# Where the second half's shared expert step stands among the first half's routed steps, and where its combine weights are turned and copied

## The chip, the cores and the metric

The kernel runs on one core of a Trainium2 chip, as one launch. The metric is the device time in microseconds (us) of one execution; less is better. For the kernel before there are three such times and one profiled execution with its trace.

## What is computed

Attention of 1024 query tokens (4 batches of 256, width 128) over 1601 context rows per batch, a gated residual, a layer norm, and then a mixture of experts with a gated residual. The change touches the second part only:

```python
weights, idx = _gate(x, w_gate)          # 16 experts in 4 groups, best 2 groups, best 4 experts
combine = (one_hot(idx, E) * weights[..., None]).sum(1)
g = silu(einsum('th,efh->tef', x, w1_e))
u = einsum('th,efh->tef', x, w3_e)
routed = einsum('tef,ehf,te->th', g * u, w2_e, combine)
shared = silu(x @ w1_s.T) * (x @ w3_s.T) @ w2_s.T
x = x + tanh(g_ffn[0]) * (routed + shared)
```

`x` is the layer norm of the tokens after attention. All 16 experts are computed for every token, and `combine` (zero for the experts not chosen) weighs them. A hidden width of 64 puts two experts into 128 rows, and the two shared experts fill 128 rows as well.

## The kernel before, in words

Each engine has a program written out by hand, and counting semaphores order the engines among each other. An engine takes its own instructions in the order in which they are written.

The attention part (scores, softmax, weighting) fills the first two thirds. The expert part follows, overlapping its end. Its 1024 tokens are cut in two halves of 512 (`HALVES`), and the hidden rows in `FT` = 9 tiles of 128: 8 routed ones (two experts each) and one shared. That makes 18 steps (`STEPS`), numbered i = 0 to 17: step 0 is the shared tile of the first half, 1 to 8 its routed tiles, step 9 the shared tile of the second half, 10 to 17 its routed tiles. A step passes through these pieces:

- `up(i)` on TensorE (helper `product`, L914 to L916): two products of three matmuls each, with the weights w1 and w3 split in a high and a low part, into the PSUM tiles `h1` and `h3` (rings of three).
- `silu_of(i)` on ScalarE (L529): silu of `h1`. From step 2 on it waits until the gate of step i-2 has read the buffer.
- `gate(i)` on VectorE: silu times `h3`. In a routed step (L810) it writes `gated`; in a shared step (L807) it writes `z` at once.
- `combine(i)` on VectorE (L825), routed steps only: `gated` times `weight[w]`, which holds the combine weights of two experts, spread over the 128 rows by a DMA. It waits for that DMA (`l_weight`) and for `z_hi` and `z_lo` of the step three before.
- `z_high(i)` on ScalarE (L535) rounds `z` to the high part; the loop issues it after `silu_of(i+1)`. `z_low` on GpSimd (L436) takes the remainder. The last two steps (`END_STEPS`) have neither.
- `down(i)` on TensorE, `LAG` = 3 steps behind `up`: matmuls L1066 and L1067 need `z_hi`, L1069 needs `z_lo`; they add into `acc[h]`, a PSUM bank for each half. The last two steps use L1061. `acc[1]` is the bank `ps_m`.

The bank `ps_m` also serves the preparation of the combine weights. The chain for the second half is: `logits(3)` on TensorE, `exp_logits(1)` on ScalarE, `router(1, 0..3)` on VectorE (called after `combine(5)` and `combine(6)`; its last two instructions, L777, write `comb`), `turn_comb(1)` on TensorE (four transposes, L1026, into `ps_m`), `move_comb(1)` on ScalarE (L539, `ps_m` to `combT`), and `weights(1)` on SyncE (eight broadcasting DMAs, L372). `down` of the first step of the second half overwrites `ps_m`, so it waits for `s_combT_sb`.

TensorE's loop at i = 9 issues `up(9)`, `turn_comb(1)`, `down(6)`. ScalarE's loop at i = 9 issues `silu_of(9)`, `move_comb(1)`, `z_high(8)`. `finish(0)` on VectorE (L834) adds the residual of the first half; it comes after `combine(12)` and waits for nine `down` steps. `finish(1)` ends the kernel, with the output DMAs (L380).

Of the kernel before, what the change touches and what calls it, by code (L numbers as in the profile page):

```python
# [55 lines left out]
HALVES = 2  # L56
HTOK = TOKENS // HALVES
HTILES = TILES // HALVES
FT = EXPERTS * HIDDEN // P + 1
WCOLS = FT * P  # L60
STEPS = HALVES * FT
END_STEPS = 2
PIECES = 2
PT_RING = 3
# [3 lines left out]
LAG = 3  # L68

TURN_Y3 = 4  # L70
LOGITS3 = TURN_Y3 + 1
TURN_COMB1 = LOGITS3 + 4
WARM = (8, 2, 1)

ALU = mybir.AluOpType
# [6 lines left out]
def build(nc, x, ctxT, ctxN, ctxTail, wq, wk, wvT, wgT, w1T, w3T, w2T, g_xattn, g_ffn, outT):  # L82
    with ExitStack() as stack:
# [81 lines left out]
        done_keys = cN[:, 0:BATCHES - 1, :].rearrange("p a b -> p (a b)")  # L165
        done_scores = cT_lo[:, :, :].rearrange("p a b -> p (a b)").bitcast(F32)
        done_hi = cT_hi[:, :, :].rearrange("p a b -> p (a b)").bitcast(F32)
        ROUTED = FT - 1
        COPIES = P // EXPERTS
        weight = [done_keys[:, k * BANK:(k + 1) * BANK] for k in range(ROUTED)] \  # L170
            + [done_scores[:, k * BANK:(k + 1) * BANK] for k in range(ROUTED // 2)] \
# [74 lines left out]
        s_down = sem("s_down")  # L246
# [52 lines left out]


        def is_shared(i):
            return i % FT == 0

        def w_tile(i):
            t = FT - 1 if is_shared(i) else i % FT - 1
            return slice(t * P, (t + 1) * P)

        def routed_steps(i):

            return i + 1 - (i // FT + 1)  # L310

        def gate_done(eng, i):

# [129 lines left out]
        def _(act):  # L443
# [125 lines left out]
            first = PAIRS * (BATCHES - 1)  # L569
# [14 lines left out]
            for i in range(2, STEPS):  # L584
                if i == TURN_Y3:
                    move_y(3)
                silu_of(i)
                if i == TURN_COMB1:
                    move_comb(1)
                if i == LOGITS3:  # L590

                    nc.scalar.activation(scrap[:, :], tgates[:, 0:1], ACT.Exp)
                    move_logits(3)
                    exp_logits(1)
                if i - 1 < STEPS - END_STEPS:
                    z_high(i - 1)
# [3 lines left out]
        def _(dve):  # L600
# [227 lines left out]
            def finish(h):  # L828

                w = HTOK // PIECES  # L830
                dve.wait_ge(s_down, STEPS - 1 + PIECES if h == HALVES - 1 else FT * (h + 1))
                for n in range(PIECES):
                    a = h * HTOK + n * w
                    nc.vector.scalar_tensor_tensor(out=out_sb[:, a:a + w], in0=acc[h][:, n * w:(n + 1) * w],  # L834
                                                   scalar=tgates[:, 1:2], in1=x1T[:, a:a + w],
                                                   op0=ALU.mult, op1=ALU.add).then_inc(s_out, 1)
# [56 lines left out]
            for i in range(3, STEPS):  # L893
                gate(i)
                combine(i)
                if i == TURN_Y3 - 1:
                    yT_low(3)
                if i == LOGITS3:
                    router(1, 0)
                    router(1, 1)  # L900
                if i == LOGITS3 + 1:
                    router(1, 2)
                    router(1, 3)
                if i == FT + LAG:
                    finish(0)
            finish(1)

# [2 lines left out]
        def _(pe):  # L910
# [111 lines left out]
            def turn_comb(h):  # L1022
                pe.wait_ge(s_comb, 2 * (h + 1))
                pe.wait_ge(s_logit_sb, BATCHES if h else BATCHES - 1)
                for t in range(HTILES):
                    ins = nc.tensor.transpose(ps_m[:, t * P:(t + 1) * P], comb[:, t, :], ident[:, :])  # L1026
                ins.then_inc(s_combT, 1)

            def up(i):
                h = i // FT  # L1030
                tok = slice(h * HTOK, (h + 1) * HTOK)
                if i == 0:
                    pe.wait_ge(s_exp, NCH * TILES)
                    pe.wait_ge(s_whi, 2)
                    pe.wait_ge(s_wlo, 2)
                    pe.wait_ge(s_yTlo, QT)
                if i == H_RING - 1:
                    pair_moved(pe, PAIRS * BATCHES - 2)
                    pair_moved(pe, PAIRS * BATCHES - 1)
                if i >= H_RING:  # L1040
                    pe.wait_ge(s_silu, i - H_RING + 1)
                product(h1[i % H_RING], (w_hi[:, 0, w_tile(i)], w_lo[:, 0, w_tile(i)],
                                    yT_hi[:, tok], yT_lo[:, tok])).then_inc(s_h1, 1)
                if i >= H_RING:
                    gate_done(pe, i - H_RING)
                product(h3[i % H_RING], (w_hi[:, 1, w_tile(i)], w_lo[:, 1, w_tile(i)],
                                    yT_hi[:, tok], yT_lo[:, tok])).then_inc(s_h3, 1)

            def down(i):
                h = i // FT  # L1050
                if i == 0:
                    pe.wait_ge(s_whi, 3)
                    pe.wait_ge(s_wlo, 3)
                    pe.wait_ge(s_oT, BATCHES)
                if i == FT:
                    pe.wait_ge(s_combT_sb, HALVES)
                first, last = i % FT == 0, i % FT == FT - 1
                if i >= STEPS - END_STEPS:
                    for n, m in enumerate(pieces(i)):
                        pe.wait_ge(s_z, i + n + 1)  # L1060
# [72 lines left out]
            for i in range(3, STEPS + LAG):  # L1133
                if i < STEPS:
                    up(i)
                if i == LOGITS3:
                    logits(3)
                if i == TURN_COMB1:
                    turn_comb(1)
                if i == TURN_Y3:  # L1140
                    turn_y(3)
                down(i - LAG)


# [36 lines left out]
```

## Time and profile before

| what | us |
|---|---|
| median of 3 runs | 121.02 (120.67 to 121.44) |
| profiled execution, its own time | 121.11 |
| its span, first to last instruction | 118.3 |
| outside the span | 2.8 |

Rows of the trace give the start and duration of an instruction or of a run of equal ones, in us from the start of the span. "Idle before" is time in which that engine had nothing to run, and the name behind the arrow is what ended it. PE is TensorE's matmuls, DVE is VectorE, ACT is ScalarE, POOL is GpSimd, SPq the DMAs that SyncE issued. Consecutive matmuls overlap in the records: one of 512 columns is shown with 0.40 us, but the next starts 0.23 us later. Buffers share names: in the expert part the tiles `silu`, `gated` and two of the three `z` are shown as `probs`, the third `z` as `cT`, `h1` and `h3` as `ps_s` or `ps_x`, and the accumulators as `ps_x`. The spread combine weights are `cN`, `cT_lo` or `cT_hi`.

### The profile page before, as it was taken

Reading aid. Unit: us, or ns where it says so; the run is one execution under the profiler, and the core shown is the slowest. Engines: PE = TensorE matmul, PEld = TensorE weight load, DVE = VectorE, ACT = ScalarE, POOL = GpSimd, SP = SyncE. Lnnn points to the kernel's source line nnn. Section 1 sums busy time; section 2 is a strip of 40 time slices with the busy share of each in tenths; the row PEclk is TensorE's granted clock in tenths of the full one; section 3 lists DMA queues with packets and bytes.
Section 4 is the critical chain, followed back from the end, with each engine's and each line's share of the span. In section 5 each row is a group of like instructions: output and inputs, shape, how many; then the busy total and the mean of one; then the engine's idle time right before and its main releaser. Section 6 shows DMA issues by size and latency. Waiting matters only on the chain.

```text
span 118.3 us, 1889 instructions
## 1 busy us (share of the span) xinstructions
PE 107.7 (91%) x568; PEld 91.6 (77%) x568; DVE 90.0 (76%) x255; ACT 65.8 (56%) x144; POOL 49.9 (42%) x42
## 2 busy tenths in 40 slices
PE   5879989999999999999999998997999379999990
PEld 5769977979989889798989887875886348888850
DVE  1578978827849939795699998589999974999742
ACT  4165999577197192746665432349973083746500
POOL 2240821292706606220170203059661368796910
PEclk9999999999999999999999999999999999999999
DMA  3997699970060000000000000399700008995002
GB/s 87 319 387 264 244 419 423 416 286 27 0 202 6 0 0 0 0 0 0 0 6 0 0 3 0 88 203 249 174 1 0 0 0 190 211 242 159 3 3 89
DMA packets 6370, 13.89 MB, mean 117 GB/s; under 512 B 1108, under 2 KB 2776, under 8 KB 6360
## 3 DMA queue, kind: packets, MB, share of 16 engines
q1 hardware_dynamic: 6072, 13.65, 37.4%
q10 hardware_dynamic: 288, 0.13, 0.4%
q8 instruction: 4, 0.07, 0.2%
q14 instruction: 6, 0.05, 0.1%
HBM read 9.06 MB, written 0.52 MB: 81 GB/s over the span
## 4 chain that ended last, share of the span: by engine, by line
PE 51%; DVE 16%; POOL 10%; issue 9%; DMA 6%; ACT 5%; SPq 1%; DVEq 0%; POOLq 0%
PE ps_x L984 11%; POOL z_lo L436 9%; PE ps_x L968 7%; PE ps_s L914 6%; PE ps_s L916 5%; PE ps_s L915 5%; DMA x_sb<-in_x 3%; ACT probs L472 3%; DMA cN<-combT 3%; DVE attn_scale L683 2%; PE ps_x L1069 2%; PE ps_x L916 2%; PE ps_x L915 2%; DVE chunk_max L657 2%; PE ps_x L914 2%
## 5 line engine op out<-in xcount | busy, mean ns | idle before, releaser
L984 PE MATMUL ps_x<-pT,cN 128*128 128x256 f32 (+1 forms) x104 | 26.9, 381 | 0.2
L436 POOL TENSOR_TENSOR z_lo<-probs,z_hi 128x512 fp32r<-128x512 f32 x11 | 17.1, 1559 | 13.4 <-ACT z_hi L535 13.4
L984 PEld LDWEIGHTS ps_x<-pT,cN 128*128 128x128 f32 (+1 forms) x104 | 17.7, 190 | 2.0 <-issue 0.7
L657 DVE TENSOR_REDUCE chunk_max<-ps_s 128x1 f32<-128x800 f32 (+2 forms) x21 | 14.3, 706 | 3.0 <-PE ps_s L916 3.0
L968 PE MATMUL ps_x<-ident,probs 128*128 128x128 f32 (+1 forms) x104 | 16.0, 274 | 0.5 <-ACT probs L472 0.5
L472 ACT ACTIVATE probs<-ps_s,neg_max 128x800 f32<-128x800 f32 (+2 forms) x21 | 14.6, 709 | 2.5 <-DVE neg_max L663 2.4
L395 POOL TENSOR_TENSOR rstd<-vareps,neghalf 128x2 f32<-128x2 f32 (+1 forms) x7 | 5.9, 847 | 23.6 <-DVE vareps L625 23.5
L484 ACT COPY pT<-ps_x 128x512 f32<-128x512 f32 x16 | 9.4, 586 | 11.6 <-PE ps_x L968 11.4
L968 PEld LDWEIGHTS ps_x<-ident,probs 128*128 128x128 f32 (+1 forms) x104 | 12.7, 140 | 3.0 <-ACT probs L472 0.8
L405 POOL TENSOR_TENSOR cT_lo<-cT,cT_hi 128x800 fp32r<-128x800 f32 (+2 forms) x9 | 10.5, 1194 | 10.6 <-ACT cT_hi L452 10.6
L410 POOL TENSOR_TENSOR w_lo<-w_raw,w_hi 128x1152 fp32r<-128x1152 f32 x3 | 7.9, 2641 | 13.4 <-DVE w_hi L652 13.4
L535 ACT CAST z_hi<-probs 128x512 fp32r<-128x512 f32 x11 | 6.8, 621 | 11.7 <-DVE probs L825 11.7
L914 PE MATMUL ps_s<-cT_hi,q_hi 128*128 128x400 f32 (+1 forms) x28 | 11.4, 409 | 0.1
L914 PE MATMUL ps_s<-yT_hi,w_hi 128*128 128x512 f32 x24 | 9.9, 415 | 0.0
L916 PE MATMUL ps_s<-cT_hi,q_lo 128*128 128x400 f32 (+1 forms) x28 | 9.7, 346 | 0.0
L915 PE MATMUL ps_s<-cT_lo,q_hi 128*128 128x400 f32 (+1 forms) x28 | 9.6, 344 | 0.0
L916 PE MATMUL ps_s<-yT_hi,w_lo 128*128 128x512 f32 x24 | 9.5, 395 | 0.0
L915 PE MATMUL ps_s<-yT_lo,w_hi 128*128 128x512 f32 x24 | 9.4, 393 | 0.0
L452 ACT CAST cT_hi<-cT 128x800 fp32r<-128x800 f32 (+2 forms) x12 | 7.0, 645 | 3.8 <-DMA cT<-in_ctxT 3.8
L674 DVE COPY pT<-ps_x 128x512 f32<-128x512 f32 (+1 forms) x12 | 7.0, 597 | 2.4 <-PE ps_x L968 2.3
L436 POOL TENSOR_TENSOR z_lo<-cT,z_hi 128x512 fp32r<-128x512 f32 x5 | 7.9, 1588 | 1.1 <-ACT z_hi L535 1.1
L529 ACT ACTIVATE probs<-ps_s 128x512 f32<-128x512 f32 x12 | 7.2, 598 | 1.8 <-PE ps_s L916 1.8
(131 smaller groups left out, 233.7 us busy)
## 6 DMA issues: line engine op xcount, KB each, us to landing
cN<-in_ctxN SPq DMA_DIRECT2D x4, 768.0 KB
cT<-in_ctxT SPq DMA_DIRECT2D x3, 800.5 KB, 10.5
cN<-combT SPq DMA_DIRECT2D x8, 256.0 KB, 4.9
cT_lo<-combT SPq DMA_DIRECT2D x4, 256.0 KB, 4.2
cT_hi<-combT SPq DMA_DIRECT2D x4, 256.0 KB, 5.0
w_raw<-in_w1T SPq DMA_DIRECT2D x1, 576.0 KB, 10.3
w_raw<-in_w3T SPq DMA_DIRECT2D x1, 576.0 KB, 11.2
w_raw<-in_w2T SPq DMA_DIRECT2D x1, 576.0 KB, 3.7
```

Source lines behind the costliest of these rows:

```text
L405: nc.gpsimd.tensor_tensor(cT_lo[:, b % 2, a:e], cT[:, b % 2, a:e], cT_hi[:, b % 2, a:e].bitcast(F32), ALU.subtract).then_inc(s_cTlo, 1)
L410: nc.gpsimd.tensor_tensor(w_lo[:, k, :], w_raw[:, k % 2, :], w_hi[:, k, :].bitcast(F32), ALU.subtract).then_inc(s_wlo, 1)
L436: nc.gpsimd.tensor_tensor(z_lo[:, k, :], z[i % Z_RING], z_hi[:, k, :].bitcast(F32), ALU.subtract).then_inc(s_zlo, 1)
L472: nc.scalar.activation(probs[:, b % 2, qt, a:e].rearrange("p (k w) -> p k w", k=banks), chunk_scores(s, c), ACT.Exp, bias=neg_max[:, s:s + 1],
L484: nc.scalar.copy(pT[0:r, g % PT_RING, 0:w], ps_t[0:r, g % 2, 0:w]).then_inc(s_pT["act"], 1)
L529: nc.scalar.activation(silu[i % 2][:, m], h1[i % H_RING][:, m], ACT.Silu).then_inc(s_silu, 1)
L657: nc.vector.tensor_reduce(chunk_max[:, s, c:c + 1], chunk_scores(s, c), AX.XY, ALU.max).then_inc(s_cmax, 1)
L914: nc.tensor.matmul(out, lh, rh, start=True, stop=False)
L915: nc.tensor.matmul(out, lh, rl, start=False, stop=False)
L916: return nc.tensor.matmul(out, ll, rh, start=False, stop=True)
L968: ins = nc.tensor.transpose(ps_t[0:rows(t), g % 2, o:o + P], probs[:, b % 2, qt, t * P:t * P + rows(t)], ident[:, :])
L984: ins = nc.tensor.matmul(ps_o[:, 0:SEQ], cN[0:r, b, t * D:(t + 1) * D], pT[0:r, g % PT_RING, n * SEQ:(n + 1) * SEQ], start=(t == 0), stop= ...
```

## The change

The order of the steps is now a list. Step 0 is still the shared tile of the first half and 1 to 6 its first six routed tiles, but step 7 is the shared tile of the second half, and steps 8 and 9 are the last two routed tiles of the first half. Steps 10 to 17 are as before. `turn_comb(1)` now follows `down(6)` on TensorE, where it stood ahead of it. `move_comb(1)` on ScalarE now follows `silu_of(8)` and stands ahead of `z_high(7)`; it stood behind `silu_of(9)`. The router's calls stay where they were. `finish(0)` moves from behind `combine(12)` to behind `combine(13)` and waits for ten `down` steps. `acc[1]` is started by `down(7)`, which therefore carries the wait for `s_combT_sb` that `down(9)` had.

```diff
-STEPS = HALVES * FT
+ROUTED = FT - 1
+SHARED = FT - 1
+SHARED1_AT = 7
+STEP_ORDER = [(0, SHARED)] + [(0, t) for t in range(ROUTED)] + [(1, t) for t in range(ROUTED)]
+STEP_ORDER.insert(SHARED1_AT, (1, SHARED))
+STEPS = len(STEP_ORDER)
+FIRST_STEP = [min(i for i, (k, _) in enumerate(STEP_ORDER) if k == h) for h in range(HALVES)]
+LAST_STEP = [max(i for i, (k, _) in enumerate(STEP_ORDER) if k == h) for h in range(HALVES)]
...
-TURN_COMB1 = LOGITS3 + 4
+TURN_COMB1 = 9
+MOVE_COMB1 = 8
+ROUTER1_AT = {5: (0, 1), 6: (2, 3)}
...
         def is_shared(i):
-            return i % FT == 0
+            return STEP_ORDER[i][1] == SHARED
         def w_tile(i):
-            t = FT - 1 if is_shared(i) else i % FT - 1
+            t = STEP_ORDER[i][1]
...
         def routed_steps(i):
-            return i + 1 - (i // FT + 1)
+            return sum(not is_shared(k) for k in range(i + 1))
...
                 silu_of(i)
-                if i == TURN_COMB1:
+                if i == MOVE_COMB1:
                     move_comb(1)
...
-                dve.wait_ge(s_down, STEPS - 1 + PIECES if h == HALVES - 1 else FT * (h + 1))
+                dve.wait_ge(s_down, STEPS - 1 + PIECES if h == HALVES - 1 else LAST_STEP[h] + 1)
...
-                if i == LOGITS3:
-                    router(1, 0)
-                    router(1, 1)
-                if i == LOGITS3 + 1:
-                    router(1, 2)
-                    router(1, 3)
-                if i == FT + LAG:
+                if i in ROUTER1_AT:
+                    for part in ROUTER1_AT[i]:
+                        router(1, part)
+                if i == LAST_STEP[0] + LAG + 1:
                     finish(0)
...
             def down(i):
-                h = i // FT
+                h = STEP_ORDER[i][0]
...
-                if i == FT:
+                if i == FIRST_STEP[1]:
                     pe.wait_ge(s_combT_sb, HALVES)
-                first, last = i % FT == 0, i % FT == FT - 1
+                first, last = i == FIRST_STEP[h], i == LAST_STEP[h]
...
                 if i == LOGITS3:
                     logits(3)
-                if i == TURN_COMB1:
-                    turn_comb(1)
                 if i == TURN_Y3:
                     turn_y(3)
                 down(i - LAG)
+                if i == TURN_COMB1:
+                    turn_comb(1)
```

The lines of the changed kernel are numbered 5 (TensorE) or 8 (ScalarE and VectorE) higher. On TensorE, from the second product of `up(9)` on, before:

```order
L914 MATMUL ps_s<-yT_hi,w_hi 128x512 [waits s_gated]
L915 MATMUL ps_s<-yT_lo,w_hi 128x512
L916 MATMUL ps_s<-yT_hi,w_lo 128x512
L1026 MATMUL ps_x<-ident,comb 128x128 [waits s_logit_sb,s_comb]
L1026 MATMUL ps_x<-ident,comb 128x128 x3
L1066 MATMUL ps_x<-z_hi,w_hi 128x512 [waits s_zhi]
L1067 MATMUL ps_x<-z_hi,w_lo 128x512
L1069 MATMUL ps_x<-z_lo,w_hi 128x512 [waits s_zlo]
L914 MATMUL ps_s<-yT_hi,w_hi 128x512 [waits s_silu]
L915 MATMUL ps_s<-yT_lo,w_hi 128x512
```

and after the change:

```order
L919 MATMUL ps_s<-yT_hi,w_hi 128x512 [waits s_gated]
L920 MATMUL ps_s<-yT_lo,w_hi 128x512
L921 MATMUL ps_s<-yT_hi,w_lo 128x512
L1071 MATMUL ps_x<-z_hi,w_hi 128x512 [waits s_zhi]
L1072 MATMUL ps_x<-z_hi,w_lo 128x512
L1074 MATMUL ps_x<-z_lo,w_hi 128x512 [waits s_zlo]
L1031 MATMUL ps_x<-ident,comb 128x128 [waits s_logit_sb,s_comb]
L1031 MATMUL ps_x<-ident,comb 128x128 x3
L919 MATMUL ps_s<-yT_hi,w_hi 128x512 [waits s_silu]
L920 MATMUL ps_s<-yT_lo,w_hi 128x512
```

The three matmuls of `down(6)` now stand ahead of the transposes of `comb`. `up(10)` follows both.

On ScalarE, from the silu of step 8 (the row that writes `probs` from `ps_x`) on, before:

```order
L529 ACTIVATE probs<-ps_x 128x512 [waits s_gated,s_h1]
L535 CAST z_hi<-probs 128x512 [waits s_down,s_z]
L529 ACTIVATE probs<-ps_s 128x512 [waits s_gated,s_h1]
L539 COPY combT<-ps_x 128x512 [waits s_combT]
L535 CAST z_hi<-cT 128x512 [waits s_down,s_z]
L529 ACTIVATE probs<-ps_s 128x512 [waits s_gated,s_h1]
L535 CAST z_hi<-probs 128x512 [waits s_down,s_z]
```

and after:

```order
L537 ACTIVATE probs<-ps_x 128x512 [waits s_gated,s_h1]
L547 COPY combT<-ps_x 128x512 [waits s_combT]
L543 CAST z_hi<-probs 128x512 [waits s_down,s_z]
L537 ACTIVATE probs<-ps_s 128x512 [waits s_z,s_h1]
L543 CAST z_hi<-cT 128x512 [waits s_down,s_z]
L537 ACTIVATE probs<-ps_s 128x512 [waits s_gated,s_h1]
L543 CAST z_hi<-probs 128x512 [waits s_down,s_z]
```

The copy of `combT` now stands behind the silu of step 8. The rows behind it are `z_high(7)`, `silu_of(9)` and `z_high(8)`; before, `z_high(7)` and `silu_of(9)` stood ahead of the copy.

On VectorE, from the last instruction of the router on (steps 7, 8 and 9), before:

```order
L777 TENSOR_TENSOR comb<-r_w,r_winv 128x4x64
L810 TENSOR_TENSOR probs<-probs,ps_s 128x512 [waits s_silu,s_h3]
L825 TENSOR_TENSOR probs<-probs,cN 128x512 [waits l_weight6,s_gated,s_zlo,s_zhi]
L810 TENSOR_TENSOR probs<-probs,ps_x 128x512 [waits s_silu,s_h3]
L825 TENSOR_TENSOR cT<-probs,cN 128x512 [waits l_weight7,s_gated,s_zlo,s_zhi]
L807 TENSOR_TENSOR probs<-probs,ps_s 128x512 [waits s_h3,s_silu,s_zlo,s_zhi]
```

and after:

```order
L785 TENSOR_TENSOR comb<-r_w,r_winv 128x4x64
L815 TENSOR_TENSOR probs<-probs,ps_s 128x512 [waits s_h3,s_silu,s_zlo,s_zhi]
L818 TENSOR_TENSOR probs<-probs,ps_x 128x512 [waits s_silu,s_h3]
L833 TENSOR_TENSOR cT<-probs,cN 128x512 [waits l_weight6,s_gated,s_zlo,s_zhi]
L818 TENSOR_TENSOR probs<-probs,ps_s 128x512 [waits s_silu,s_h3]
L833 TENSOR_TENSOR probs<-probs,cN 128x512 [waits l_weight7,s_gated,s_zlo,s_zhi]
```

The product that writes `z` directly (a shared step, one instruction) now comes first, and the two routed steps with two instructions each come behind it.

## Rows read from the trace of the kernel before

**Rows 1.** The page, its first line and part 1 (busy us, share, instructions).
```profile
span 118.3 us, 1889 instructions
...
PE 107.7 (91%) x568; PEld 91.6 (77%) x568; DVE 90.0 (76%) x255; ACT 65.8 (56%) x144; POOL 49.9 (42%) x42
```

**Rows 2.** Busy time by stretch: length, busy us of each engine (instructions), granted clock, DMA.
```profile
91.50:97.60 6.10, 3.36 (x17) 2.40 (x16) 5.15 (x16) 2.92 (x7) 3.07 (x3) 1.00 0.00 0
97.60:113.20 15.60, 15.60 (x67) 12.68 (x68) 12.51 (x20) 8.28 (x16) 12.51 (x8) 1.00 0.65 152
```

**Rows 3.** Waits from 88 us on: who for whom, total us, times, longest.
```profile
PE ps_x L1026 <- DVE comb L777: 2.0, 1, 2.0
...
DVE probs L825 <- DMA cT_lo<-combT: 1.5, 1, 1.5
...
PE ps_x L1069 <- POOL z_lo L436: 0.8, 1, 0.8
```

**Rows 4.** Timeline of TensorE: start, us, line, tiles [idle before <-releaser].
```profile
73.03 0.66 PE L1026 MATMUL ps_x<-ident,comb 128*128 128x128 f32 x4 [0.53 <-DVE comb L777]
...
93.60 0.66 PE L1026 MATMUL ps_x<-ident,comb 128*128 128x128 f32 x4 [1.97 <-DVE comb L777]
94.01 0.48 PE L1066 MATMUL ps_x<-z_hi,w_hi 128*128 128x512 f32 x1
...
94.79 0.40 PE L914 MATMUL ps_s<-yT_hi,w_hi 128*128 128x512 f32 x1
...
96.42 0.39 PE L1067 MATMUL ps_x<-z_hi,w_lo 128*128 128x512 f32 x1
97.58 0.50 PE L1069 MATMUL ps_x<-z_lo,w_hi 128*128 128x512 f32 x1 [0.77 <-POOL z_lo L436]
...
113.00 0.39 PE L1069 MATMUL ps_x<-z_lo,w_hi 128*128 128x512 f32 x1
```

**Rows 5.** Timeline of VectorE.
```profile
93.46 0.68 DVE L810 TENSOR_TENSOR probs<-probs,ps_s 128x512 f32<-128x512 f32 x1
94.28 0.69 DVE L825 TENSOR_TENSOR probs<-probs,cN 128x512 f32<-128x512 f32 x1
94.88 0.68 DVE L810 TENSOR_TENSOR probs<-probs,ps_x 128x512 f32<-128x512 f32 x1
95.70 0.69 DVE L825 TENSOR_TENSOR cT<-probs,cN 128x512 f32<-128x512 f32 x1
...
99.91 0.69 DVE L825 TENSOR_TENSOR probs<-probs,cT_lo 128x512 f32<-128x512 f32 x1 [1.50 <-DMA cT_lo<-combT]
...
103.65 0.86 DVE L834 SCALAR_TENSOR_TENSOR xnT<-ps_x,tgates,x1T 128x256 f32<-128x256 f32 x2
...
105.25 1.45 DVE L825 TENSOR_TENSOR probs<-probs,cT_lo 128x512 f32<-128x512 f32 x1
...
110.78 0.73 DVE L825 TENSOR_TENSOR probs<-probs,cT_hi 128x512 f32<-128x512 f32 x1
```

**Rows 6.** Timeline of ScalarE.
```profile
73.73 0.58 ACT L539 COPY combT<-ps_x 128x512 f32<-128x512 f32 x1 [0.72 <-PE ps_x L1026]
...
95.00 0.62 ACT L535 CAST z_hi<-probs 128x512 fp32r<-128x512 f32 x1 [3.17 <-DVE probs L825]
...
96.02 0.58 ACT L539 COPY combT<-ps_x 128x512 f32<-128x512 f32 x1
96.48 0.63 ACT L535 CAST z_hi<-cT 128x512 fp32r<-128x512 f32 x1
```

**Rows 7.** Timeline of GpSimd.
```profile
91.41 1.26 POOL L436 TENSOR_TENSOR z_lo<-probs,z_hi 128x512 fp32r<-128x512 f32 x1 [2.57 <-ACT z_hi L535]
95.70 1.83 POOL L436 TENSOR_TENSOR z_lo<-probs,z_hi 128x512 fp32r<-128x512 f32 x1 [3.03 <-ACT z_hi L535]
...
110.93 1.74 POOL L436 TENSOR_TENSOR z_lo<-probs,z_hi 128x512 fp32r<-128x512 f32 x1
```

**Rows 8.** Timeline of SyncE's DMA queue.
```profile
96.62 3.08 SPq L372 DMA_DIRECT2D cT_lo<-combT  x4
```

More of the change, by code:

```diff
@@ L167, in build @@
         done_hi = cT_hi[:, :, :].rearrange("p a b -> p (a b)").bitcast(F32)
-        ROUTED = FT - 1
         COPIES = P // EXPERTS
@@ L1049, in down @@
             def down(i):
-                h = i // FT
+                h = STEP_ORDER[i][0]
                 if i == 0:
```

## The prediction, made before the changed kernel was run

> **What bounds the kernel now.** I read the page first, then the table of stretches, then the waits of the last 30 us, and then the timelines of the engines side by side. The page shows TensorE busy for 107.7 of 118.3 us [rows 1]: a change pays where it closes a gap of TensorE, and hardly elsewhere. By stretch, TensorE is busy for 15.60 of the 15.60 us from 97.6 to 113.2, and only for 3.36 of the 6.10 us from 91.5 to 97.6 [rows 2]. That one stretch holds 2.74 us of gaps, and the list of waits names them: 2.0 us for `comb`, the router's result, and 0.8 us for `z_lo` [rows 3]. The third wait in that list, VectorE's 1.5 us for a spread weight, stands beside a TensorE that never stops.
>
> The timeline gives the places. `turn_comb(1)` starts at 93.60, when VectorE's last router instruction is done, after 1.97 us of idling. Behind it, `down(6)` starts at 94.01 and `up(10)` at 94.79. The third matmul of `down(7)` waits for `z_lo(7)` until 97.58, after 0.77 us idle [rows 4]. After that TensorE issues a matmul every 0.23 us: from 97.58 to the L1069 of `down(15)` at 113.00 [rows 4] lie 66 matmuls. A step of nine takes 2.1 us. Whatever is gained at 97.58 reaches the end, as long as no other engine becomes late behind it.
>
> **The change part by part.** No arithmetic is added or taken away: each step has the same instructions, and the table only says which tile a step holds. Up to the router's end VectorE has the same program, so `comb` is ready at 93.54 and the transposes cannot start before 93.60. Step 7 needs the second half's normed tokens in place of the first half's; `logits(3)`, which stands two steps ahead of `up(7)` on TensorE, has waited for them, so this costs nothing.
>
> *`down(6)` ahead of the transposes.* Its three matmuls took 94.79 - 94.01 = 0.78 us behind them [rows 4]. Now they run inside the wait: `z_lo(6)` is done at 91.41 + 1.26 = 92.67 [rows 7], so L1069 starts at about 92.75 and ends well before 93.60. This moves `up(10)` from 94.79 to 94.01 and is worth 0.78 us if what follows keeps up. It doesn't quite: by the earlier start `down(7)` could reach its L1069 at about 95.95, and `z_lo(7)` is the next thing late. So the gain is decided by when `z_lo(7)` comes.
>
> *The chain to `z_lo(7)`.* Transposes start at 93.60. In the first half the copy of `combT` started 73.73 - 73.03 = 0.70 us after the transposes [rows 4, 6], so `move_comb(1)` starts at 94.30. The next instruction on ScalarE came 96.48 - 96.02 = 0.46 us after such a copy [rows 6]: `z_high(7)` starts at 94.76 and ends after 0.63 us, at 95.39. Its `z(7)` is there by then: the shared step needs one VectorE instruction, from 93.46 to 94.14, where the routed one had two, to 94.97 [rows 5]. So the new wait in front of `z_high(7)` costs 0.6 us against what `z(7)` alone would allow, but `z_high(7)` is still 0.24 us earlier than its 95.00 of before [rows 6].
>
> *GpSimd.* `z_lo(7)` took 1.83 us and `z_lo(6)` 1.26 us [rows 7]. The longer one started together with `combine(8)` (95.70 to 96.39) and ended at 97.53, 1.14 us after it. The one at 110.93 ended at 112.67, 1.16 us after the `combine` of 110.78 to 111.51 [rows 5, 7]. The rows read as if the two engines took turns. With `combine(7)` gone, `gate(8)` starts 0.60 us after `gate(7)` and `combine(8)` 0.82 us after that (the spacings of 94.28, 94.88, 95.70 [rows 5]): 94.06 and 94.88 to 95.57. `z_lo(7)` can start at 95.46 and ends at 95.57 + 1.15 = 96.72, or 95.46 + 1.27 = 96.73 without any turn-taking. L1069 of `down(7)` starts at about 96.79 in place of 97.58: 0.79 us gained. If `combine(8)` slipped onto `z_lo(7)` as before, the 1.83 us would apply: 97.29 and 97.35, a gain of 0.23. These are the two ends; I take 0.79, since the two operations are 0.6 us apart in the new order.
>
> The Trainium skill ("SBUF — State Buffer", section "Who interferes with whom") says that a VectorE instruction with both inputs in SBUF and a GpSimd instruction that reads SBUF exclude each other for the whole instruction, whoever starts first. The trace agrees in kind: `combine` (two SBUF inputs) once took 1.45 us in place of 0.69 [rows 5]. By the rule alone `z_lo(7)` would end at 95.57 + 1.26 = 96.83, and the sum would be 0.1 us smaller.
>
> *Earlier `combT`.* The copy moves from 96.02 to 94.30, and with it the eight DMAs on SyncE's queue, which first started at 96.62 [rows 8]: 1.7 us earlier. The queue holds nothing ahead of them. The wait of VectorE at 99.91, 1.50 us long [rows 5], goes. TensorE was not waiting for it, so this is worth nothing by itself, but it gives VectorE room. `silu_of(9)` is now behind the copy and starts near 95.3 against 95.53, so it is not late either.
>
> *`finish(0)` one step later.* Two instructions, 0.8 us of VectorE, from 103.65 [rows 5]. They now fall behind `combine(13)`, near 105.0, so VectorE has one step less to recover before the end. The L1069 of `down(15)` stood at 113.00 and its `z_lo(15)` was done at 110.93 + 1.74 = 112.67 [rows 4, 7]: 0.33 us of slack. With TensorE 0.79 us earlier, `z_lo(15)` must be earlier by 0.46 us too. VectorE starts that stretch with 1.5 us won, but it will lose some of it to more frequent collisions with GpSimd, 0.76 us each at worst (1.45 against 0.69 [rows 5]). From nothing to 0.5 us can be lost; I take 0.2.
>
> *Sum.* 0.79 - 0.2 = 0.6 us. The profiled execution took 121.11 us, so 120.5 by its own time. The median is 0.09 us lower, at 121.02: 120.4 us. With the ends, 0.79 - 0 and 0.23 - 0.5, the likeliest case spans 120.2 to 121.3.
>
> **The rivals.** A measurement of this kernel can tell about 1% (1.2 us) from no change.
>
> *Both gaps close: faster by over 1%.* If `z_lo(7)` were ready by 95.95, `down(7)` would not wait, and to the 0.78 us of `down(6)` would come the gap in front of L1069: 97.58 less the 96.65 at which it could have issued (96.42 + 0.23 [rows 4]), 0.93 us. Together 1.71 us, 119.3. For it speaks that `z(7)` alone is ready at 94.14. Against it, the copy, `z_hi` and `z_lo` stand in line behind the transposes, 0.70 + 0.46 + 0.63 + 1.26 us = 3.05 us from 93.60, at best 96.65. It needs an earlier `comb`, and the router is untouched.
>
> *The gain is given back.* `z_lo(7)` collides with `combine(8)` (gain 0.23 us), and the slack at `z_lo(15)` is missed by about as much: the time stays at 121.0. The tight 0.33 us speaks for it; the time that VectorE wins from the earlier weights speaks against.
>
> *Slower: VectorE and GpSimd collide in every step.* The place is the stretch from 97.6 on. A step costs VectorE 0.82 us from `gate` to `combine`, and 1.45 - 0.09 = 1.36 us from there to the next `gate` if `combine` always has to wait for `z_lo`: 2.18 us against TensorE's 2.1. Over eight steps with `finish(0)` that is 8 x 0.08 + 0.79 = 1.4 us; if in place of that every second `z_lo` is stretched by 1.83 - 1.26 = 0.57 us in a chain that TensorE waits for, 4 x 0.57 = 2.3 us. Less the 0.79 gained, the time is 0.6 to 1.5 us over before: 122.1 in the middle. It decides from the point where `combine` comes after the start of `z_lo` in most steps. Before, this happened fully once in eight steps [rows 5]; and GpSimd was busy for 12.51 of 15.60 us there [rows 2], so it has slack, which speaks against. The skill's section named above, by which the one that starts first keeps the other out, is the rule behind this rival: with VectorE no longer held up by a DMA, who starts first is decided anew in each step, and it sides with neither.
>
> *The change does not do what it says.* If `down(7)` had to wait for the copy of `combT` rather than for `z_lo`, the move would be void. The copy ends at 94.88 and `down(7)` is due at 95.49, so there is 0.6 us of room. This case ends near 121.0 and is held in the second rival.
>
> **How the numbers follow.** The forecast case (gain 0.3 to 0.8 us) has 0.60, given back 0.20, both gaps closed 0.12, slower 0.08. The predicted time is 120.4 us. The range must take in the forecast's own ends and the case given back, with the spread of the runs before (120.67 to 121.44) upon them, and part of the others: 119.5 to 121.5 us. Faster by over 1% (below 119.8): the 0.12 of its rival and 0.03 of scatter, 0.15. Slower by over 1% (above 122.2): most of its rival, 0.06. Within 1%: 0.79.
>
> **What would show it.** In the changed profile the transposes should start near 93.6 with `down(6)` done before them; the wait for `comb` should shrink from 2.0 to about 0.6 us, and a wait for `z_lo(6)` of about 0.7 us should appear. `move_comb(1)` should start near 94.3, `z_high(7)` near 94.8, `z_lo(7)` should take about 1.3 us and end near 96.7. L1069 of `down(7)` should start near 96.8, and the last one near 112.2 or 112.4. VectorE's wait for `cT_lo` should be gone. I am wrong if `comb` comes at another time than 93.5, if `z_lo(7)` takes 1.8 us, or if TensorE shows waits for `z_lo` between 97 and 112.

## The result, and the profile after

The changed kernel took 119.95 us (median of 20 runs, 119.68 to 121.95), the kernel before 120.89 us (median of 20 runs, 119.7 to 122.73). The ratio is 0.9938, with a 95% interval of 0.9916 to 0.9961: 0.75 us faster, between 0.5 and 1.0. In some sets a few runs lie over 1.5% above the fastest of their kernel: the ratios leave these out, the medians and the counts of runs below do not.

Everything up to the router follows the loads at the start of the program, and the waits for these vary between executions by a microsecond and more. The first lines of the page of the changed kernel:

```profile
span 119.7 us, 1889 instructions
...
PE 108.3 (90%) x568; PEld 90.5 (76%) x568; DVE 91.6 (76%) x255; ACT 65.9 (55%) x144; POOL 49.8 (42%) x42
```

Its span is 119.7 us, longer than the 118.3 of [rows 1], although the kernel is faster. This execution itself took 121.47 us, the second slowest of the 20. The loss lies ahead of the change: the list of waits up to 75 us has

```profile
ACT cT_hi L460 <- DMA cT<-in_ctxT: 5.5, 2, 3.0
```

where the kernel before has

```profile
ACT cT_hi L452 <- DMA cT<-in_ctxT: 3.8, 2, 2.4
```

and the first half's transposes of `comb` start at 74.97 against 73.03 [rows 4]. So the two profiles are compared from the router on, with all times of the changed kernel less 1.94 us.

The waits of the last 30 us, to be set beside [rows 3]:

```profile
PE ps_x L1074 <- POOL z_lo L444: 1.2, 2, 0.6
...
PE ps_x L1031 <- DVE comb L785: 0.4, 1, 0.4
```

The wait for `comb` has shrunk from 2.0 to 0.4 us, and two waits for `z_lo` stand in place of one. VectorE's wait for the DMA of a spread weight is no longer in the list. The timelines, engine by engine, answer to [rows 4 to 7]. TensorE:

```profile
74.97 0.66 PE L1031 MATMUL ps_x<-ident,comb 128*128 128x128 f32 x4 [0.53 <-DVE comb L785]
...
94.66 0.50 PE L1074 MATMUL ps_x<-z_lo,w_hi 128*128 128x512 f32 x1 [0.62 <-POOL z_lo L444]
95.54 0.66 PE L1031 MATMUL ps_x<-ident,comb 128*128 128x128 f32 x4 [0.38 <-DVE comb L785]
...
98.76 0.50 PE L1074 MATMUL ps_x<-z_lo,w_hi 128*128 128x512 f32 x1 [0.57 <-POOL z_lo L444]
...
103.15 0.50 PE L1074 MATMUL ps_x<-z_lo,w_hi 128*128 128x512 f32 x1
...
114.39 0.49 PE L1074 MATMUL ps_x<-z_lo,w_hi 128*128 128x512 f32 x1
...
115.57 1.03 PE L1066 MATMUL ps_x<-cT,w_raw 128*128 128x256 f32 x4
```

`down(6)` ends before the transposes start. These start at 95.54, which is 93.60 in the count of before: `comb` was not earlier. The L1074 of `down(7)` starts at 98.76 (96.82 in that count, against 97.58). VectorE:

```profile
94.72 0.76 DVE L785 TENSOR_TENSOR comb<-r_w,r_winv 128x256 f32<-128x256 f32 x2
95.40 0.68 DVE L815 TENSOR_TENSOR probs<-probs,ps_s 128x512 f32<-128x512 f32 x1
...
96.81 0.69 DVE L833 TENSOR_TENSOR cT<-probs,cN 128x512 f32<-128x512 f32 x1
...
98.76 1.76 DVE L833 TENSOR_TENSOR probs<-probs,cN 128x512 f32<-128x512 f32 x1
...
107.00 0.86 DVE L842 SCALAR_TENSOR_TENSOR xnT<-ps_x,tgates,x1T 128x256 f32<-128x256 f32 x2
```

ScalarE:

```profile
96.23 0.59 ACT L547 COPY combT<-ps_x 128x512 f32<-128x512 f32 x1 [2.48 <-PE ps_x L1031]
96.72 0.62 ACT L543 CAST z_hi<-probs 128x512 fp32r<-128x512 f32 x1
```

GpSimd:

```profile
97.42 1.29 POOL L444 TENSOR_TENSOR z_lo<-probs,z_hi 128x512 fp32r<-128x512 f32 x1 [2.81 <-ACT z_hi L543]
98.65 1.32 POOL L444 TENSOR_TENSOR z_lo<-cT,z_hi 128x512 fp32r<-128x512 f32 x1
...
112.58 1.74 POOL L444 TENSOR_TENSOR z_lo<-probs,z_hi 128x512 fp32r<-128x512 f32 x1
```

`combine(8)` now starts 0.6 us ahead of `z_lo(7)`, which takes 1.29 us in place of 1.83. One step later the order is the other: `combine(9)` (98.76) starts just behind `z_lo(8)` (98.65), stands until GpSimd is through, and takes 1.76 us. The table sets what was predicted beside what the trace shows, in us of the count of before.

| event | before | predicted | after |
|---|---|---|---|
| third matmul of `down(6)` | behind the transposes | 92.75 | 92.72 |
| transposes of `comb` | 93.60 | 93.60 | 93.60 |
| copy of `combT` | 96.02 | 94.30 | 94.29 |
| `z_high(7)` | 95.00 | 94.76 | 94.78 |
| `z_lo(7)`, start and duration | 95.70, 1.83 | 95.46, 1.27 | 95.48, 1.29 |
| third matmul of `down(7)` | 97.58 | 96.79 | 96.82 |
| third matmul of `down(15)` | 113.00 | 112.2 to 112.4 | 112.45 |
| last matmuls | 114.09 | | 113.63 |

In the trace the change is worth 114.09 - 113.63 = 0.46 us from the router on.

### The profile page after: what moved, and what is told of

Same layout as the page of the kernel before. It is cut to its first block, busy times and chain, and to the rows that moved or that the text cites. A ratio compares the mean times of both kernels' runs of the same rounds, so it can differ in the third digit from the quotient of the medians.

```text
span 119.7 us, 1889 instructions
## 1 busy us (share of the span) xinstructions
PE 108.3 (90%) x568; PEld 90.5 (76%) x568; DVE 91.6 (76%) x255; ACT 65.9 (55%) x144; POOL 49.8 (42%) x42
## 4 chain that ended last, share of the span: by engine, by line
PE 49%; DVE 17%; POOL 10%; issue 10%; ACT 6%; DMA 5%; DVEq 0%; POOLq 0%; ACTq 0%
PE ps_x L989 11%; POOL z_lo L444 8%; PE ps_x L973 6%; PE ps_s L919 6%; PE ps_s L921 5%; PE ps_s L920 5%; ACT probs L480 3%; DMA cN<-combT 3%; DMA x_sb<-in_x 3%; DVE attn_scale L691 2%; PE ps_x L1074 2%; POOL rstd L403 2%; PE ps_x L921 2%; PE ps_x L920 2%; DVE chunk_max L665 2%
## 5 line engine op out<-in xcount | busy, mean ns | idle before, releaser
L1074 PE MATMUL ps_x<-z_lo,w_hi 128*128 128x512 f32 x16 | 6.8, 427 | 2.0 <-POOL z_lo L444 2.0
```

The source lines that it names most:

```text
L1074: nc.tensor.matmul(acc[h][:, :], w_hi[:, 2, w_tile(i)], z_lo[:, k, :], start=False, stop=last).then_inc(s_down, 1)
```

## The experiments

A measure free of the loads at the start is the time from the last two instructions that write `comb` (call their start C) to the start of the last matmuls: 21.31 us before (92.78 to 114.09), 20.85 us after (94.72 to 115.57). Two profiles of one kernel differ in it by at most 0.03 us, so it is used beside the measured ratio.

### Which part pays: the transposes alone, or the steps alone

`e1_turn_only` keeps the old step order:

```diff
-                if i == TURN_COMB1:
-                    turn_comb(1)
                 if i == TURN_Y3:
                     turn_y(3)
                 down(i - LAG)
+                if i == TURN_COMB1:
+                    turn_comb(1)
```

> The old step order, and only the transposes of comb moved behind down(6) on TensorE. Theory: the third matmul of down(7) waits for z_lo(7), whose chain (two VectorE instructions for a routed step, then z_high, then a z_low beside combine(8)) is untouched, so the 0.78 us that down(6) no longer takes behind the transposes are lost in a longer wait for z_lo(7): ratio to before 1.000, within 0.002, and a z_low of step 7 that takes about 1.8 us. Rival (the order on TensorE alone gives the gain): 0.994.

Measured: ratio 1.002 (0.9986 to 1.0055), C to the last matmuls 21.28 us. TensorE's rows:

```profile
93.05 0.50 PE L1069 MATMUL ps_x<-z_lo,w_hi 128*128 128x512 f32 x1 [0.62 <-POOL z_lo L436]
93.92 0.66 PE L1026 MATMUL ps_x<-ident,comb 128*128 128x128 f32 x4 [0.37 <-DVE comb L777]
...
97.90 0.50 PE L1069 MATMUL ps_x<-z_lo,w_hi 128*128 128x512 f32 x1 [1.17 <-POOL z_lo L436]
```

The wait for `comb` fell to 0.37 us, a wait of 0.62 us for `z_lo(6)` came ahead of it, and the wait for `z_lo(7)` grew from 0.77 to 1.17 us. `z_lo(7)` still took 1.82 us, and the third matmul of `down(7)` starts 4.79 us after C (93.11), where it was 4.80 in the kernel before. The move on TensorE alone hands its whole gain on to the next wait, as the theory had it.

`e2_steps_only` is the changed kernel with that edit undone: new step order, copy of `combT` behind silu 8, `finish(0)` late, but the transposes ahead of `down(6)`.

> The new step order with the copy of combT behind silu 8, but the transposes ahead of down(6), as before the change. Theory: z_lo(7) comes as early as with the whole change, and down(6) merely fills the wait for it, so the L1069 of down(7) waits 0.1 us instead of 0.6 and starts at the same place: ratio 0.994, the same as the whole change within 0.002. Rival (down(6) ahead of the transposes is what pays): 1.000.

Measured: ratio 0.9989 (0.9958 to 1.0021), but C to the last matmuls 20.85 us, exactly that of the whole change.

```profile
93.71 0.66 PE L1031 MATMUL ps_x<-ident,comb 128*128 128x128 f32 x4 [1.97 <-DVE comb L785]
...
96.95 0.50 PE L1074 MATMUL ps_x<-z_lo,w_hi 128*128 128x512 f32 x1
```

The gap ahead of the transposes is back at 1.97 us, and yet the third matmul of `down(7)` starts 4.05 us after C (92.90), as in the changed kernel (98.76 - 94.72 = 4.04). In the trace the new order of steps, with the copy's place, makes the whole gain without the move on TensorE. The times did not show it: each theory was half right.

`e3_all`, the changed kernel on the same chip:

> The changed kernel itself, beside its parts on one chip. All theories: ratio 0.992 to 0.996.

Measured: ratio 0.9918 (0.9888 to 0.9947), a little below the range expected, and 20.85 us from C. Its interval and that of `e2_steps_only`, on the same chip, do not overlap.

`e2b_steps_only`, the second look:

> The kernel of e2_steps_only once more: its trace from comb to the last matmul was the same as the whole change's (20.85 us), but its measured ratio was 0.999 against 0.992. Theory (the trace is right, and the difference lies in the loads at the start, which vary by a microsecond between executions): 0.992 to 0.997. Rival (the order of down(6) and the transposes matters in a way that the profiled execution does not show): 0.998 to 1.001 again.

Measured: ratio 0.998 (0.9951 to 1.0009), 20.88 us from C, and again 1.98 us of idling ahead of the transposes. The value is that of the rival: the order of `down(6)` and the transposes matters in the times and not in the profiled executions. (This interval alone reaches into the theory's range; the two sets together, with the one of `e3_all`, speak for the rival.)

### What the profiled execution does not show: the gap and the clock

Each timed run also reports its span and the mean of TensorE's granted clock. Counted by these:

| kernel | longest gap behind step 6 | runs | clock below 0.99 | of these, below 0.986 | median us |
|---|---|---|---|---|---|
| before | 1.97 us | 84 | 39 | 24 | 120.80 |
| steps only (both) | 1.97 | 24 | 14 | 10 | 120.69 |
| transposes only | 1.17 | 12 | 1 | 0 | 120.91 |
| whole change (all) | 0.62 | 39 | 2 | 0 | 119.88 |

(For "before" these are the three sets of runs beside the experiments.) The low readings lie between 0.981 and 0.986. A reading of 0.986 comes in every kernel of the table; the profile of one such run, shown below with `e5_zhigh_first`, has its fall at the start of the program. Readings under 0.986 come 34 times in the 108 runs with a gap of 1.97 us. The other runs here with a shorter gap or a filled one, 107 with those of the experiments below, have none; only `e6_gate7_early`, whose gap is longer, has 3 in 6. That gave a theory, and a test: fill the gap with work that nobody uses.

```diff
                 if i == TURN_COMB1:
+                    pe.wait_ge(s_logit_sb, BATCHES)
+                    for _ in range(8):
+                        nc.tensor.matmul(ps_m, w_hi[:, 0, 0:P], yT_hi[:, 0:HTOK], start=True, stop=True)
                     turn_comb(1)
```

> The kernel before, with eight matmuls of 512 columns whose result nobody uses issued into the free bank ps_m ahead of the transposes of comb (1.86 us of the 2.1 us in which TensorE has nothing to do there). Theory (two effects: the chain to z_lo(7) is worth 0.45 us in every execution, and the uninterrupted gap of 1.97 us costs more in a part of the executions, in which TensorE's granted clock falls behind it): from comb's last VectorE instructions to the last matmul 21.3 us as before, but executions with a mean granted clock below 0.99 fall from 25 of 55 to at most 2 of 12, and the ratio is 0.996. Rival (the gap costs only its own length): clocks as in the kernel before, ratio 1.000.

Measured: 0 of 12 runs below 0.99, against 14 of the 29 runs of the kernel before on the same chip; 120.45 us against 120.69, ratio 0.998 (0.9954 to 1.0006) where 0.996 was expected; 21.30 us from C. The rows:

```profile
92.34 2.02 PE L1141 MATMUL ps_x<-yT_hi,w_hi 128*128 128x512 f32 x8
94.49 0.65 PE L1026 MATMUL ps_x<-ident,comb 128*128 128x128 f32 x4
```

The eight matmuls run beside the wait, and the transposes start with no idle time ahead. That the lower clock goes with the gap is shown by the counts. That the filling saves time is not shown: the medians differ by 0.24 us, and the interval holds a ratio of 1.

The same edit in the kernel with the steps alone, `e9_steps_fill`:

> The same filling in the kernel of e2_steps_only (new step order, transposes ahead of down(6)), whose ratio was 0.999 and 0.998 with 14 of 24 executions at a clock below 0.99. Theory: from comb to the last matmul 20.85 us as in it, at most 2 of 12 executions with the lower clock, ratio 0.992 as the whole change. Rival (down(6) ahead of the transposes pays in another way than by cutting the gap): 0.998.

Measured: ratio 0.9956 (0.9917 to 0.9996), median 120.07 us, 20.85 us from C. Three of 12 runs read below 0.99, one more than the limit of 2. All three read 0.986 (spans 119.7 to 120.8 us); none was under 0.986, where the unfilled kernel had 10 of 24. The ratio lies between the two theories, and its interval holds both 0.992 and 0.998, so it does not decide between them. By its value the filled kernel is nearer to the whole change on the same chip (0.9938, below) than the unfilled one was to the whole change (0.9989 against 0.9918).

`e3b_all`, the changed kernel once more on that chip:

> The changed kernel again, on the same chip as the two above. Ratio 0.991 to 0.995; at most 2 of 12 executions with a mean granted clock below 0.99.

Measured: ratio 0.9938 (0.9913 to 0.9963), 119.81 us, 1 of 12 below 0.99 (at 0.986), 20.85 us from C.

`e10_gap_again`, one more look at the kernel with the unbroken gap:

> One more profiled execution of the kernel of e2_steps_only, which has the uninterrupted gap of 1.97 us and showed a mean granted clock below 0.99 in 14 of 24 executions, none of them the profiled one. Theory: if this execution is one of those, the clock falls in the stretch that begins just behind the gap, some matmuls there are spaced 0.43 us in place of 0.23, and from comb to the last matmul it takes 0.5 to 1 us more than 20.85 us. Rival: the fall lies at the start of the program, where TensorE also idles, and the end takes 20.85 us as ever. If the clock reads 1.0 it tells nothing.

Measured: clock 1.000, 120.53 us beside 120.44 for the kernel before. From C it took 20.86 us, as ever. It tells nothing on the clock: no profile of a kernel with the gap of 1.97 us caught the lower one, so where it falls in them is not shown. `e6_gate7_early` below did, with a longer gap.

### Can the second gap be closed too

`e5_zhigh_first` puts the copy of `combT` behind `z_high(7)` on ScalarE:

```diff
-                if i == MOVE_COMB1:
-                    move_comb(1)
...
                 if i - 1 < STEPS - END_STEPS:
                     z_high(i - 1)
+                if i == MOVE_COMB1:
+                    move_comb(1)
```

> The changed kernel with the copy of combT behind z_high(7) on ScalarE instead of ahead of it. Counted from the start of comb's last two VectorE instructions (call it C), z_lo(7) ended at C + 3.99 in the changed kernel and the L1069 of down(7) started at C + 4.04. Theory (the copy holds z_high(7) back): z_high(7) now starts at C + 1.4, z_lo(7) at C + 2.1, at the same moment as combine(8). If GpSimd comes first, z_lo(7) ends at C + 3.4 and the matmul gains 0.6 us (C to the last matmul 20.3 instead of 20.85 us, ratio to before about 0.988); if combine(8) comes first, z_lo(7) ends at C + 3.95 and the gain is under 0.1 us (ratio as the whole change, 0.992 to 0.994). Rival (the copy's place does not matter, comb alone decides): no change of any of these times.

Measured: ratio 0.9937 (0.9911 to 0.9964), 20.81 us from C (95.21 in this profile). GpSimd:

```profile
97.30 1.84 POOL L444 TENSOR_TENSOR z_lo<-probs,z_hi 128x512 fp32r<-128x512 f32 x1 [2.20 <-ACT z_hi L543]
```

`z_lo(7)` starts 0.6 us earlier, 2.09 us after C, and takes 1.84 us: `combine(8)` came first, and the 0.6 us went into the wait for it. It was the second of the two branches: 0.04 us gained. The copy does hold `z_high(7)` back by 0.6 us, but taking it out gains next to nothing, since `z_lo(7)` then meets `combine(8)`.

This profile has a mean clock of 0.986. Its table of stretches shows where (length, busy us of TensorE and its weight loads, VectorE, ScalarE, GpSimd, granted clock, DMA):

```profile
8.00:9.00 1.00, 0.13 (x1) 0.14 (x1) 0.63 (x3) 0.88 (x3) 0.34 (x1) 1.00 0.98 371
9.00:10.00 1.00, 1.00 (x5) 0.97 (x5) 1.00 (x3) 0.37 (x1) 0.00 (x0) 0.58 1.04 426
10.00:11.00 1.00, 1.00 (x4) 0.99 (x3) 0.28 (x1) 0.00 (x0) 0.00 (x0) 0.50 1.17 310
...
13.00:14.00 1.00, 1.00 (x7) 1.00 (x6) 0.84 (x3) 1.00 (x3) 0.04 (x1) 1.00 0.66 231
```

TensorE is busy for 0.13 us from 8 to 9; in the next stretch the granted clock is 0.58 and then 0.50, which is the lower of its two levels (1.2 GHz against 2.4); from 13 on it is 1.00 again. This is at the start, where all kernels wait for loads.

`e6_gate7_early` adds to this that `gate(7)`, a single instruction now, stands ahead of the router's last two parts:

```diff
-                gate(i)
+                if i != SHARED1_AT:
+                    gate(i)
                 combine(i)
...
+                if i == SHARED1_AT - 1:
+                    gate(SHARED1_AT)
                 if i in ROUTER1_AT:
```

> As the run before, and gate(7), the single VectorE instruction of the shared step, stands ahead of the router's last two parts. Theory: comb comes 0.6 us later, but z_lo(7) is done before it, so TensorE waits for comb alone (about 1.3 us) and no longer for z_lo(7); the L1069 of down(7) starts 0.3 us earlier than with the whole change, seen from combine(6), and the collisions behind it fall differently: last matmul 23.4 us after combine(6) instead of 23.66; ratio 0.990 to 0.993. Rival (the router's end is all that counts): 0.6 us slower than the whole change, ratio about 0.998.

Measured: ratio 1.0116 (1.0076 to 1.0156), slower than both. C came 4.90 us after `combine(6)` in place of 2.8, not 0.6 but 2.1 us later. VectorE's rows, then GpSimd's:

```profile
93.54 1.00 DVE L771 COPY r_top<-r_masked 128x16 f32<-128x16 f32 x1
94.57 1.19 DVE L772 TENSOR_SCALAR r_wsum<-r_wsum 128x4 f32<-128x4 f32 x1
```

```profile
93.23 2.50 POOL L444 TENSOR_TENSOR z_lo<-probs,z_hi 128x512 fp32r<-128x512 f32 x2 [2.57 <-ACT z_hi L543]
```

Two tiny instructions of the router, which take 0.17 us each in the other profiles, took 1.00 and 1.19 us: `z_lo(6)` and `z_lo(7)` now ran back to back beside the router (2.50 us, the first until 94.50), and the copy (L771) ended at 94.54 and the TENSOR_SCALAR (L772) at 95.76, each within 0.04 us of the end of a `z_lo`. These two delays of 0.83 and 1.02 us, with the 0.6 us of `gate(7)` and less the 0.35 us that a later product of the router (L779, 0.20 us here) took less, make the 2.1 us. The Trainium skill ("SBUF — State Buffer", section "Who interferes with whom") lists `copy` and `tensor_scalar` among the operations that can take the pair of ports that VectorE and GpSimd share, where their operands meet its conditions. The trace agrees, by the two durations above. So an early `z(7)` is worth nothing in this form: its `z_lo` delays the router that TensorE waits for.

TensorE then stood still for 2.47 us, and this execution shows what a gap can do (same columns as above):

```profile
94.00:96.00 2.00, 0.49 (x1) 0.19 (x1) 1.97 (x7) 0.16 (x1) 1.73 (x2) 1.00 0.00 0
96.00:98.00 2.00, 0.48 (x5) 0.48 (x5) 1.93 (x10) 0.00 (x0) 0.00 (x0) 1.00 0.00 0
98.00:99.00 1.00, 1.00 (x6) 0.86 (x5) 0.76 (x2) 0.79 (x2) 0.00 (x0) 0.89 0.00 0
99.00:100.00 1.00, 1.00 (x4) 0.73 (x3) 0.60 (x1) 1.00 (x3) 0.12 (x1) 0.50 0.00 0
...
101.00:102.00 1.00, 1.00 (x3) 0.78 (x3) 1.00 (x2) 0.24 (x1) 0.18 (x1) 0.50 0.95 203
102.00:103.00 1.00, 1.00 (x5) 0.80 (x4) 0.87 (x2) 0.81 (x2) 0.55 (x1) 0.90 0.97 207
```

Busy for 0.97 of the 4 us from 94 to 98, it is granted 0.89 and then 0.50 (1.2 GHz) until it climbs back in the stretch from 102 on, about 3.4 us in all, with the work already resumed at 97.52. The run reads 0.986, and five of the six runs of this kernel read below 0.99. The counts of the table suggest the same for the gap of 1.97 us; no profile shows it there.

### What bounds the router's end

`e7_short_router` leaves out, for the second half only, the four instructions that blank the chosen experts, so the combine weights of that half are others:

```diff
...
-                    for t in range(HTILES):
-                        ins = nc.vector.match_replace(...)
-                    route(ins)
...
+                    if h == 0:
+                        for t in range(HTILES):
+                            ins = nc.vector.match_replace(...)
+                        route(ins)
```

> The changed kernel with a part of the second half's router left out: the four instructions that blank the chosen experts (MATCH_REPLACE with their loads, 0.68 us), so the combine weights of the second half are others. Theory: comb comes 0.6 us earlier, the transposes follow down(6) at once, and the chain behind them (copy, z_high, z_low) moves with them: the last matmul comes 23.15 us after combine(6) instead of 23.66, ratio about 0.989. Rival (z_lo or a later collision bounds anyway): 23.6, ratio as the whole change.

Measured: ratio 0.9935 (0.9905 to 0.9964), and the last matmuls 23.67 us after `combine(6)` as with the whole change (23.66). The theory was wrong. VectorE:

```profile
92.53 0.18 DVE L781 RECIPROCAL r_winv<-r_wsum 128x4 f32<-128x4 f32 x1
92.62 1.15 DVE L782 TENSOR_TENSOR r_w<-r_masked,r_rest 128x64 f32<-128x64 f32 x1
93.81 0.76 DVE L788 TENSOR_TENSOR comb<-r_w,r_winv 128x256 f32<-128x256 f32 x2
```

and GpSimd beside it:

```profile
92.41 1.28 POOL L444 TENSOR_TENSOR z_lo<-probs,z_hi 128x512 fp32r<-128x512 f32 x1 [2.56 <-ACT z_hi L543]
```

The product L782 is one of 64 columns with two inputs in SBUF. It took 0.20 us in `e6_gate7_early`, with no GpSimd instruction beside it, 0.55 us in the kernel before and 0.57 in the changed one, and 1.15 us here. The row of the kernel before:

```profile
92.20 0.55 DVE L771 TENSOR_TENSOR r_w<-r_masked,r_rest 128x64 f32<-128x64 f32 x1
```

In `e7_short_router` it ends at 93.77, 0.08 us after `z_lo(6)` at 93.69; in the kernel before that distance is 0.08 us too (92.75 and 92.67). The time taken out of the router was given back waiting for GpSimd. So `comb` is held by the end of `z_lo(6)`, which TensorE needs as well.

### `finish(0)` one step earlier

```diff
-                if i == LAST_STEP[0] + LAG + 1:
+                if i == LAST_STEP[0] + LAG:
                     finish(0)
```

> The changed kernel with finish(0) back behind combine(12). Theory: VectorE's 0.8 us then fall one step earlier, and the last z_lo (step 15) has more slack, which gives back the 0.1 us that the last down step with z_lo lost in the profile of the changed kernel: ratio 0.993, so 0.001 better than the whole change, at the edge of what can be told; no wait of the L1069 of down(15). Rival: finish(0) now collides with an earlier step and nothing changes.

Measured: ratio 0.9914 (0.988 to 0.9948), 20.84 us from C, and the last `z_lo` at 17.85 us from C as in the changed kernel (17.86). The rival held: another collision takes its place, as the `combine` behind `finish(0)` takes 1.45 us here (`combine(13)`) and in the changed kernel (`combine(14)`). None of the versions tried is clearly better than the changed kernel.

## Why the prediction was right

120.4 us were forecast, with a likeliest range of 120.2 to 121.3 and a full one of 119.5 to 121.5; 119.95 was measured beside 120.89 for the kernel before. The time lies in the full range and below the likeliest one. The gain of 0.6 us in the forecast stands against 0.75 us (0.5 to 1.0), and part of that nearness is luck: the trace has 0.46 us, and the rest comes from something for which the forecast had no term. By its steps:

- *The stretch from 91.5 to 97.6 decides, and a gain at the third matmul of `down(7)` reaches the end.* Right: 0.76 us were gained there in the trace and 0.46 us at the end.
- *`comb` cannot be earlier.* Right, to 0.01 us. The reason, that VectorE's program up to there is the same, was incomplete: not the router's own length but the end of `z_lo(6)` holds `comb` (`e7_short_router`).
- *`down(6)` ahead of the transposes is decided by `z_lo(7)`.* Right for the chain: alone it gained nothing (`e1_turn_only`), and without it the moved step gave the same 0.46 us in the trace (`e2_steps_only`). The prediction named the two waits that take the place of the gap of 1.97 us, 0.6 for `comb` and 0.7 for `z_lo(6)`, where 0.38 and 0.62 were measured; it gave the cutting of the gap no price.
- *The chain from the copy over `z_high(7)` to `z_lo(7)`.* Right within 0.03 us at each link, with `combine(8)` out of the way of `z_lo(7)`: `z_lo(7)` took 1.29 us.
- *`finish(0)` and more frequent collisions cost 0.2 us.* It was 0.3 us, in two places that the shifted timelines show. The L1074 of `down(9)` starts at 103.15 where 103.05 was due, behind the `combine(9)` of 1.76 us. The one of `down(15)` starts at 114.39 with `z_lo(15)` ending at 112.58 + 1.74 = 114.32, and the last matmuls come another 0.1 us later. The remaining tenth lies behind the first of these: the next matmul starts 0.33 us after it (103.48), where 0.23 is usual in this trace. So the cost taken at 0.2 us was too small by 0.1, and the L1069 of `down(15)`, forecast for 112.2 to 112.4, came at 112.45. By `e4_finish_back`, the place of `finish(0)` has no part in it.
- *The rest.* The trace has 0.46 us and the times 0.75 or more (by the medians of the table, 119.88 against 120.80 us: 0.92 us). The prediction had no term for the other 0.3 to 0.45 us. That they come from what the gap of 1.97 us cost beyond its length is the likeliest reading, since the kernel with the steps alone lacks them and comes nearer when its gap is filled; it is not shown, as `e9_steps_fill` does not decide and `e1_turn_only`, whose longest gap is 1.17 us, gained nothing.

The rivals: closing both gaps was tried in two ways and does not work, since `z_lo(7)` meets either `combine(8)` or the router. The rival in which all is given back did not come: `z_lo(7)` took 1.29 us. The slower rival had the collisions right and their cost wrong. Of the eight `combine` steps from 10 to 17 one took 1.45 us, but four took 0.98 or 0.99 in place of 0.69, and `combine(9)` took 1.76; nearly every `z_lo` behind them was stretched, as it had been before. TensorE paid 0.3 us for it.

What stays open is where the other time lies. The lower clock alone does not hold it, as the runs with a clock of 0.99 or more show (medians, us):

| kernel | runs | span | outside the span | time |
|---|---|---|---|---|
| before | 45 | 118.7 | 1.97 | 120.75 |
| steps only (both) | 10 | 117.95 | 2.19 | 120.39 |
| transposes only | 11 | 118.8 | 2.31 | 120.90 |
| whole change (all) | 37 | 118.1 | 1.74 | 119.86 |
| before, gap filled | 12 | 118.6 | 1.82 | 120.45 |
| steps only, gap filled | 9 | 118.2 | 1.73 | 119.93 |

The spans fall into two groups by the order of the steps, about as the trace has it. The rest of the difference lies outside the span, where the unfilled gaps of 1.17 and 1.97 us go with about 2.0 to 2.3 us and the others with 1.7 to 1.8 us. Of the two profiled executions compared above, the one before has 2.8 us there and the one after 1.8. In the kernel before, runs with the lower clock have a longer span (119.1 against 118.7) and 1.74 us outside, so their total is nearly the same: 120.85 us. No profile shows what lies outside the span, or why a gap in the program should go with it.

## What to carry to other kernels

Moving work into a wait pays only if the next thing on that engine is not late too: follow the chain one wait further before counting the gain. Here the step with one VectorE instruction was put where that engine comes late out of a long serial stretch, and the steps with two behind it. That shortened the chain to the next result that TensorE needs, and it kept the `combine` behind it out of GpSimd's way. Two orders that reach the same point at the same time in their profiles (`e2_steps_only` and the changed kernel) differed by 0.7% in their times, and only the first leaves one gap unbroken: so compare the times, spans and clocks of all runs, and not the profiled run alone.

## What the runs showed of the hardware

- VectorE and GpSimd held each other up, in both directions. Where VectorE's instruction had two inputs in SBUF, a `combine` of 0.69 us took up to 1.76 us, and a `z_lo` of 1.27 us up to 1.85. Even small instructions of VectorE waited: the 64-column product took 0.20, 0.55 or 1.15 us by what GpSimd did beside it, a 16-column copy 1.00 in place of 0.17 us, and a 4-column `tensor_scalar` 1.19 in place of 0.17 us.
- In `e6_gate7_early` the granted clock of TensorE fell to 0.50 (1.2 GHz) behind 4 us in which the engine had been busy for 0.97, when work had already been resumed for over 1 us, and it stayed there for over 3 us. With a gap of 1.97 us the mean clock was below 0.99 in 53 of 108 runs, and under 0.986 in 34 of them; with the gap filled by unused matmuls in the kernel before, it was below 0.99 in none of 12.
